# Two mixture-of-experts layers: every token through all eight experts, or the chosen pairs sorted by expert into blocks

## What was changed

Each expert layer becomes three stages with a barrier between them. Routing normalises all tokens, picks two experts for each, counts the position of each of the 8192 pairs inside its expert's region of a DRAM array, and writes each pair's normalised row there, with the pair's number in a further column: 64 scatters of 128 rows. Zero rows pad the regions to whole blocks of 512. The blocks stage takes 23 blocks (16 full ones and up to 7 partly filled), each with rows and split weights loaded from DRAM by a block number held in a table; it transposes the rows, does the same 24 matmuls as before, transposes the result back and scatters it by pair number to another DRAM array, four scatters of 128 rows per block. The combine stage reads the two rows of each token, weights and adds them, normalises and adds to x. The setup of the state-space layer moves: its loads into the constants' block, its arithmetic to the end of the first layer's routing. Each expert's weights are packed in two parts and stored to DRAM during that routing.

```diff
-STEPS = E * FC
+TOP = 2
+PAIRS_ALL = TOP * TILES * P
+NB = PAIRS_ALL // CW + E - 1
+REGION = TILES * P // CW + 1
+PAD_BLOCKS = NB - PAIRS_ALL // CW
...
+XROW = D + 4
+W1H, W1L, W2H, W2L, BIAS, WROW = 0, F, 2 * F, 3 * F, 4 * F, 4 * F + 8
...
+XBUFS, WBUFS, ZBUFS, OBUFS = 8, 4, 3, 4
...
+    m.xg = nc.dram_tensor("moe_xg", ((E * REGION + PAD_BLOCKS) * CW, XROW), FP32, kind="Internal").ap()
+    m.z = nc.dram_tensor("moe_z", (PAIRS_ALL + (E + PAD_BLOCKS) * CW, D), FP32, kind="Internal").ap()
+    m.wpack = nc.dram_tensor("moe_wpack", (E, P, WROW), FP32, kind="Internal").ap()
...
+def load_block_weights(m, t, engine, b):
+    e = engine.value_load(t.tab[0:1, NB + b:NB + b + 1], min_val=0, max_val=E - 1)
+    engine.dma_start(t.w[:, b % WBUFS, :].bitcast(FP32), m.wpack[ds(e, 1)].rearrange("n p w -> (n p) w")).then_inc(m.w_in[b % WBUFS], 16)
...
+def moe_route(nc, k, layer, t):
...
+                        sp.wait_ge(m.pack_ready, e + 1)
+                        sp.dma_start(m.wpack[e], m.pack[:, e % RAW, :].bitcast(FP32)).then_inc(m.packed[e % RAW], 16)
...
+                sp.wait_ge(m.tab_ready, 2 * (layer + 1))
...
+                for b in range(WBUFS):
+                    load_block_weights(m, t, sp, b)
+                for e in range(E):
+                    at = sp.value_load(t.tab[0:1, 2 * NB + e:2 * NB + e + 1], min_val=0, max_val=((E - 1) * REGION + REGION - 1) * CW)
+                    sp.dma_start(m.xg[ds(at, CW), :].rearrange("(p t) d -> p t d", p=P), pad[:, e, :, :]).then_inc(m.padded, 16)
+                sp.wait_ge(m.scattered, 16 * TOP * TILES * (layer + 1))
...
+                    for i in range(CT):
+                        done = nc.tensor.matmul(lgp[:, i * E:(i + 1) * E], xt[:, c % 2, i * P:(i + 1) * P], m.gw[:, :],
+                                                start=True, stop=True)
+                    done.then_inc(m.logit_done, 1)
+                def before_me(c):
...
+                    out = pre[:, 0:CT * E].rearrange("p (t e) -> p t e", e=E)
+                    nc.tensor.matmul(out, m.before[:, :], kept[:, c % 2, :, :], start=True, stop=False)
+                    for i in range(CT - 1):
+                        rest = CT - 1 - i
+                        nc.tensor.matmul(out[:, i + 1:, :], m.ones[:, :],
+                                         kept[:, c % 2, i, :].unsqueeze(1).broadcast_to([P, rest, E]), start=False, stop=False)
+                    nc.tensor.matmul(out, m.ones[:, :], cum[:, c, :].unsqueeze(1).broadcast_to([P, CT, E]),
...
+                    for i in range(CT * c, CT * c + CT):
+                        done = nc.scalar.activation(rows[:, 0, i, 0:D], k.x[:, i, :], ACT.Identity, scale=rstd[:, i:i + 1],
+                                                    bias=shift[:, i:i + 1])
...
+                def select(c):
...
+                    ch = Chain(dve, m.dve_sel, 13 * (base + c))
+                    ch.link(nc.vector.tensor_tensor(a, lgp[:, 0:CT * E].rearrange("p (t e) -> p t e", e=E),
+                                                    m.gate_b[:, :].unsqueeze(1).broadcast_to([P, CT, E]), ALU.add))
+                    ch.link(nc.vector.tensor_scalar(a, a, 1.0 / TEMP, None, ALU.mult))
+                    for j, value in enumerate((a, b)):
+                        ch.link(nc.vector.tensor_reduce(tops[:, j, tiles], value, AX.X, ALU.max))
+                        ch.link(nc.vector.tensor_tensor(ties, value, over_tiles(tops[:, j, tiles]), ALU.is_equal))
+                        ch.link(nc.vector.tensor_tensor(picks, ties, m.prefer[:, :].unsqueeze(1).broadcast_to([P, CT, E]), ALU.mult))
+                        ch.link(nc.vector.tensor_reduce(best[:, u, :], picks, AX.X, ALU.max))
+                        ch.link(nc.vector.tensor_tensor(one[:, u, j, :, :], picks, over_tiles(best[:, u, :]), ALU.is_equal))
+                        if j == 0:
+                            ch.link(nc.vector.scalar_tensor_tensor(b, one[:, u, 0, :, :], FAR, a, ALU.mult, ALU.add))
+                    assert ch.n == 13
+                    nc.vector.tensor_tensor(kept[:, u, :, :], one[:, u, 0, :, :], one[:, u, 1, :, :], ALU.add).then_inc(m.kp_ready, 1)
...
+                def positions(c):
...
+                    nc.vector.tensor_reduce(where[:, :, tiles], part[:, u, :, :, :], AX.X, ALU.add).then_inc(m.dve_pos, 1)
+                    dve.wait_ge(m.dve_pos, n + 3)
+                    nc.vector.tensor_copy(idx[:, :, tiles], where[:, :, tiles]).then_inc(m.idx_ready, 1)
...
+                for c in range(CHUNKS):
+                    if c + 1 < CHUNKS:
+                        scale(c + 1)
+                    select(c)
+                    running(c)
+                    if c + 2 < CHUNKS:
+                        moments(c + 2)
+                    positions(c)
+                    if layer == 0:
+                        weight_lo(c)
+                tables()
+                gates()
+                if layer == 0:
+                    ssm_setup_vector(nc, k, dve, ssm_tp)
...
-                def spread_gate(c, u, e):
...
-                    nc.tensor.matmul(pbp[:, :], m.sel[:, e, :], pth[:, u, :], start=True, stop=False)
-                    nc.tensor.matmul(pbp[:, :], m.sel[:, e, :], ptl[:, u, :], start=False, stop=True).then_inc(m.pbp_ready, 1)
...
-                def gated(c, e):
...
-                    nc.vector.scalar_tensor_tensor(prod[:, e % 2, :], op[:, e % 2, :], m.b2_t[:, e:e + 1], pb[:, e % PB_BUFS, :],
-                                                   ALU.add, ALU.mult).then_inc(m.prod_ready, 1)
...
-                def add_expert(c, u, e):
...
-                        nc.gpsimd.tensor_tensor(acc[:, u, :], acc[:, u, :], prod[:, e % 2, :], ALU.add).then_inc(m.acc_done, 1)
...
+                for c in range(CHUNKS):
+                    pool.wait_ge(m.rows_ready, base + c + 1)
+                    pool.wait_ge(m.idx_ready, base + c + 1)
+                    for i in range(CT * c, CT * c + CT):
+                        for j in range(TOP):
+                            nc.gpsimd.indirect_dma_start(m.xg[:, :], bass.IndirectOffsetOnAxis(ap=idx[:, j, i:i + 1], axis=0),
+                                                         rows[:, j, i, :], None).then_inc(m.scattered, 16)
+                pool.wait_ge(m.scattered, 16 * TOP * TILES * (layer + 1))
+
+def moe_blocks(nc, k, layer, t):
...
+                def load_rows(b):
...
+                    if b >= XBUFS:
+                        sp.wait_ge(m.xin_done, g - XBUFS + 1)
+                        sp.wait_ge(m.returned[(b - XBUFS) % OBUFS], CT * loaded(b - XBUFS, OBUFS))
+                    at = sp.value_load(t.tab[0:1, b:b + 1], min_val=0, max_val=E * REGION + PAD_BLOCKS - 1)
+                    sp.dma_start(xb[:, b % XBUFS, :, :], blocks[ds(at, 1)].rearrange("n p t d -> (n p) t d")).then_inc(m.x_in[b % XBUFS], 16)
...
+                for b in range(WBUFS, NB):
+                    g = g0 + b
+                    load_rows(b)
+                    if b >= WBUFS:
+                        sp.wait_ge(m.down_done, FC * (g - WBUFS + 1))
+                        sp.wait_ge(m.osb_ready, g - WBUFS + 1)
+                        load_block_weights(m, t, sp, b)
...
+                turn_in(0)
+                for s in range(FC * NB + LAG):
+                    b, f = divmod(s, FC)
+                    if f == AT_IN and b + 1 < NB:
+                        turn_in(b + 1)
+                    if f == AT_OUT and b >= 2:
+                        turn_out(b - 2)
+                    if b < NB:
+                        up_part(b, f)
+                    if s >= LAG:
+                        down_part(*divmod(s - LAG, FC))
...
+                    if f not in HI_ON_DVE:
+                        nc.scalar.activation(hh[:, i, :], bank, ACT.Gelu, bias=bias)
+                    nc.scalar.activation(h[:, i, :], bank, ACT.Gelu, bias=bias).then_inc(m.h_ready, 1)
...
+                    nc.scalar.activation(osb[:, b % 2, :], op[:, b % 2, :], ACT.Identity,
+                                         bias=t.w[:, b % WBUFS, :].bitcast(FP32)[:, BIAS + FC:BIAS + FC + 1]).then_inc(m.osb_ready, 1)
...
+                def rows(b):
+                    g = g0 + b
+                    dve.wait_ge(m.ot_done, g + 1)
+                    if b >= OBUFS:
+                        dve.wait_ge(m.returned[b % OBUFS], CT * loaded(b - OBUFS, OBUFS))
+                    nc.vector.tensor_copy(orow[:, b % OBUFS, :, :], tout[:, :].rearrange("p (t d) -> p t d", d=D))\
...
+                for b in range(NB):
+                    pool.wait_ge(m.orow_ready, g0 + b + 1)
+                    for i in range(CT):
+                        nc.gpsimd.indirect_dma_start(m.z[:, :], bass.IndirectOffsetOnAxis(ap=xb[:, b % XBUFS, i, D:D + 1].bitcast(INT32), axis=0),
+                                                     orow[:, b % OBUFS, i, :], None).then_inc(m.returned[b % OBUFS], 16)
...
+def moe_combine(nc, k, layer, t):
...
```

(197 more changed lines are left out.)

885 lines of the change are left out of this document (446 added, 439 removed).

## The program it belongs to

```python
x = L0_attn_hidden                                   # (16, 256, 128)
x = x + 0.5 * moe(layernorm(x), ...)                 # changed
x = x + ssm(layernorm(x), ...)                       # its setup is moved
x = x + 0.5 * moe(layernorm(x), ...)                 # changed
...                                                  # three further layers

def moe(x, gate_w, gate_b, w1, b1, w2, b2, ln_g, ln_b):   # D, F, E = 128, 512, 8
    logits = (x @ gate_w + gate_b) / 0.9
    keep = top 2 of the 8 logits of each token
    gate_probs = softmax(where(keep, logits, -inf))
    h = gelu(einsum('bsd,edf->bsef', x, w1) + b1)
    expert_out = einsum('bsef,efd->bsed', h, w2) + b2
    out = einsum('bse,bsed->bsd', gate_probs, expert_out)
    return layernorm(out) * ln_g + ln_b
```

## Baseline

| | |
|---|---|
| median of three runs | 2177.01 us |
| the profiled execution, its own time | 2177.97 us |
| its span in the trace | 2176.2 us |
| TensorE (matmul) busy | 1728.0 us, 79% |
| VectorE busy | 1665.9 us, 77% |
| ScalarE busy | 1061.9 us, 49% |
| GpSimd busy | 946.8 us, 44% |
| bytes moved by DMA | 15.58 MB, 7 GB/s |

### Profiler output for the unedited kernel

How to read it: one execution, slowest core, us unless ns; L and a number is a source line. 1 busy time by engine, 2 the same in 40 slices (tenths; PEclk the granted TensorE clock), 3 DMA queues, 4 the chain that set the end, 5 groups by cost and what they waited for, 6 DMA issues and landing times. The chain is left out here.

```text
span 2176.2 us, 28482 instructions
## 1 busy us (share of the span) xinstructions
PE 1728.0 (79%) x8994; PEld 1327.3 (61%) x8994; DVE 1665.9 (77%) x2586; ACT 1061.9 (49%) x1951; POOL 946.8 (44%) x625
## 2 busy tenths in 40 slices
PE   2999999995788878886999999992665768885665
PEld 2767676674666666664776766771444368884344
DVE  3888877775777787764788778874896599994995
ACT  1866666663555555543766666671332511111332
POOL 2244433334333343311344434432464188882564
PEclk9999999997788798876999999995887789997887
DMA  3100000000000000000000000000000001111001
GB/s 83 54 1 1 1 0 1 0 1 0 1 1 0 0 0 0 0 1 0 1 1 1 0 1 0 0 1 10 1 0 7 0 1 20 19 19 20 1 0 39
DMA packets 37993, 15.58 MB, mean 7 GB/s; under 512 B 20512, under 2 KB 35728, under 8 KB 37904
## 3 DMA queue, kind: packets, MB, share of 16 engines
q1 hardware_dynamic: 35824, 14.54, 2.7%
q10 hardware_dynamic: 2080, 0.02, 0.1%
HBM read 10.36 MB, written 4.19 MB: 7 GB/s over the span
## 5 line engine op out<-in xcount | busy, mean ns | idle before, releaser
L471 DVE TENSOR_TENSOR moe_hl<-moe_h,moe_hh 128x512 fp32r<-128x512 f32 x512 | 415.2, 823 | 165.3 <-ACT moe_h L379 158.6
L378 ACT ACTIVATE moe_hh<-moe_up,moe_bias_t 128x512 fp32r<-128x512 f32 x384 | 266.6, 694 | 260.5 <-PE moe_up L303 247.7
L379 ACT ACTIVATE moe_h<-moe_up,moe_bias_t 128x512 f32<-128x512 f32 x512 | 344.3, 692 | 29.2 <-PE moe_up L303 28.8
L575 POOL TENSOR_TENSOR moe_acc<-moe_acc,moe_prod 128x512 f32<-128x512 f32 x96 | 134.4, 1400 | 272.8 <-DVE moe_prod L479 269.9
L301 PE MATMUL moe_up<-moe_xth,moe_w1h 128*128 128x512 f32 x512 | 225.5, 440 | 0.0
L302 PE MATMUL moe_up<-moe_xtl,moe_w1h 128*128 128x512 f32 x512 | 209.2, 409 | 0.0
L314 PE MATMUL moe_op<-moe_hl,moe_w2h 128*128 128x512 f32 x512 | 207.7, 406 | 0.0
L303 PE MATMUL moe_up<-moe_xth,moe_w1l 128*128 128x512 f32 x512 | 207.2, 405 | 0.0
L313 PE MATMUL moe_op<-moe_hh,moe_w2h 128*128 128x512 f32 x512 | 207.0, 404 | 0.0
L315 PE MATMUL moe_op<-moe_hh,moe_w2l 128*128 128x512 f32 x512 | 206.5, 403 | 0.0
L1818 POOL TENSOR_TENSOR attn_v<-attn_e,attn_qkvw 128x1536 f32<-128x1536 f32 (+1 forms) x32 | 136.9, 4298 | 31.8 <-ACT attn_e L1875 19.1
(11 more groups left out here) (307 smaller groups left out, 4275.2 us busy)
## 6 DMA issues: line engine op xcount, KB each, us to landing
moe_raw_w<-in_L_ffn_w_dram SPq DMA_DIRECT2D x16, 256.0 KB, 3.0
scratch<-attn_ow SPq DMA_DIRECT2D x64, 32.0 KB, 1.7
attn_back<-scratch SPq DMA_DIRECT2D x8, 256.0 KB, 2.8
out_dram<-const_x SPq DMA_DIRECT2D x1, 2048.0 KB, 8.7
ssm_setup_rows<-in_L_attn_W_in_dram SPq DMA_DIRECT2D x6, 128.0 KB
attn_p_wq<-in_L_attn_w_qkvw_dram SPq DMA_DIRECT2D x1, 256.0 KB, 2.4
fp_setup_w<-in_L_ffn_w_down_dram SPq DMA_DIRECT2D x1, 176.0 KB, 2.4
ssm_setup_wo_rows<-in_L_attn_W_out_dram SPq DMA_DIRECT2D x1, 128.0 KB
```

Source lines behind the costliest of these rows:

```text
L378: nc.scalar.activation(hh[:, b, :], up[:, bank, :], ACT.Gelu, bias=m.b1_t[:, s:s + 1])
L379: nc.scalar.activation(h[:, b, :], up[:, bank, :], ACT.Gelu, bias=m.b1_t[:, s:s + 1]).then_inc(m.h_ready, 1)
L471: nc.vector.tensor_tensor(hl[:, b, :], h[:, b, :], hh[:, b, :].bitcast(FP32), ALU.subtract)\
L575: nc.gpsimd.tensor_tensor(acc[:, u, :], acc[:, u, :], prod[:, e % 2, :], ALU.add).then_inc(m.acc_done, 1)
```

## Measured

The kernel now needs 15.2% less time.

The changed kernel took 1846.99 us (median of 4 runs, 1844.66 to 1849.86) against 2178.25 us for the kernel before, measured again beside it: a ratio of 0.848 with a 95% interval of 0.846 to 0.850. The profiled execution took 1846.75 us with a span of 1845.0 us, 331.2 us less than the span before.

What follows compares the result with a forecast made beforehand. TensorE was taken to set the pace in the expert layers. Each layer falls from 500 to 345 us; 2177 less 310 and 12 is 1855, leaned to 1845 us for cheaper scatters, range 1785 to 1930.

Steps and rivals of the forecast that it cites:

- a lean towards cheaper scatters: Final adjustment of the forecast: leaning slightly to the cheap side for scatters took the total from 1855 to 1845 us.
- routing: First new serial stage of each expert layer: 110 us, with 90 for 64 scatters, 12 of lead and 8 for loads.
- blocks: Middle stage of each expert layer: 23 passes, 175 us, plus 15 to fill and drain the pipeline, 190 in all.
- barriers and combining: End of each expert layer: combining 40 us, from 8 chunks of about 4 us and a start, plus barriers 5.
- A pass at 7.6 us: TensorE's pass over 512 tokens in the expert layers: old 7.3 us, gate work out, eight transposes in, giving 7.6.
- the ring between VectorE and ScalarE: Combine stage: sum, scale, normalise and weigh wait for each other; opening this was forecast to save 14 us over 16 chunks.
- Scatters at 1.4 us: GpSimd's cost per scatter, taken from a tiny operation's 1.39 us: 90 us for 64 in routing, 129 for 92 in blocks.
- The strongest way to the other side: Scatters cost far more, passing the old 500 us a layer at 2.7 us each; slower overall had chance 0.05.
- The setup under the scatters, 12 us earlier: State-space setup moves under the first layer's routing scatters, so that layer starts some 12 us earlier.
- The clock, left inside the range: Fewer busy stretches of TensorE may cost a little clock or give it back; no size given, covered by the range.

## Looking back

### Why the time was as predicted, and which terms were not

1845 us was predicted, and 1847 came. The main cause of the gain is the number of passes: each expert layer does 23 passes of 512 rows instead of 64, and a pass costs TensorE 6.4 us in the sorted form. With the passes put back to 64 and all else of the change kept, the kernel took 2367 us, against 1849 with 23 and 2182 for the kernel before. So 82 passes fewer give 518 us, and the rest of the change, sorting and joining included, takes 185 us of it back. The direction and the mechanism were right. The sum was close because errors in its terms offset each other, and part of that is luck: the terms gave 1855 us, and the 10 us from there to 1845 were a lean towards cheaper scatters that no term backed in that size. For the second layer:

| term | predicted | measured |
|---|---|---|
| routing | 110 | 103.2 (823.4 to 926.6) |
| blocks | 190 | 159.7 (926.6 to 1086.3) |
| barriers and combining | 45 | 69.0 (1086.3 to 1155.3) |
| sum | 345 | 331.9 |

**A pass at 7.6 us: the step that failed.** The prediction took the old 7.3 us, dropped the gate and added eight transposes. Measured are 91 steps of 1.602 us from 931.8 to 1077.6, 6.41 us a pass, so 27 us a layer too much. Most of it lies in the 7.3, a mean of 380 us in which routing and norms of the neighbouring chunks were mixed in. The starts of TensorE's passes in the kernel before show it, timeline:

```profile
287.47 0.50 PE L301 MATMUL moe_up<-moe_xth,moe_w1h 128*128 128x512 f32 x1
...
293.90 0.50 PE L301 MATMUL moe_up<-moe_xth,moe_w1h 128*128 128x512 f32 x1
...
322.26 0.50 PE L301 MATMUL moe_up<-moe_xth,moe_w1h 128*128 128x512 f32 x1
...
330.37 0.60 PE L278 MATMUL moe_tp<-const_ident,moe_gates 128*8 128x128 f32 x4 [2.26 <-DVE moe_gates L456]
...
331.56 0.56 PE L301 MATMUL moe_up<-moe_xth,moe_w1h 128*128 128x512 f32 x1
```

The pass from 287.47 to 293.90 holds its 24 matmuls and the gate's two and takes 6.43 us; the one from 322.26 to 331.56 takes 9.30, since TensorE waits in it for the next chunk's gates. The eight passes of a chunk come to 58.5 us where eight clean ones are 51.4: 0.88 us a pass of other work and of waiting for it, which the prediction paid for again as routing and combine stages of their own. The remaining 0.3 us is the exchange of gate for transposes. The prediction's 7.6 implies 1.3 us for the transposes, from the 0.66 us of busy time of a group of four, and so 1.0 for the gate. Measured by starts, a clean pass takes 6.43 us before and 6.45 after, so the exchange costs next to nothing. The gate itself is worth less than 1.0: leaving its two matmuls and the copy out of the old kernel took 77 us off, 0.60 us for each of 128 passes (0.86 on a clean pass, 6.43 against 5.57). Six matmuls and a group of transposes in the changed kernel, timeline:

```profile
1002.08 0.40 PE L629 MATMUL ffn_up<-ffn_xth,moe_w 128*128 128x512 f32 x1
...
1002.32 0.40 PE L630 MATMUL ffn_up<-ffn_xtl,moe_w 128*128 128x512 f32 x1
1002.55 0.40 PE L631 MATMUL ffn_up<-ffn_xth,moe_w 128*128 128x512 f32 x1
1002.78 0.40 PE L640 MATMUL ffn_op<-ffn_hh,moe_w 128*128 128x512 f32 x1
...
1003.02 0.39 PE L641 MATMUL ffn_op<-ffn_hl,moe_w 128*128 128x512 f32 x1
...
1003.25 0.40 PE L642 MATMUL ffn_op<-ffn_hh,moe_w 128*128 128x512 f32 x1
1003.48 0.60 PE L607 MATMUL ffn_tin<-const_ident,ffn_xb 128*128 128x128 f32 x4
...
1003.84 0.48 PE L629 MATMUL ffn_up<-ffn_xth,moe_w 128*128 128x512 f32 x1
1004.15 0.40 PE L630 MATMUL ffn_up<-ffn_xtl,moe_w 128*128 128x512 f32 x1
```

The starts are 0.233 us apart, a group of four transposes takes 0.36, and the matmul behind it 0.31. 24 matmuls and two groups are thus 6.47 us, against 6.45 from pass to pass: read by starts, TensorE's instructions one behind the other fill the pass, which the 380 us mean could not say.

**Combining at 40 us and barriers at 5: also mis-sized, the other way.** The timeline at the end of the second layer's blocks:

```profile
1085.64 0.69 DVE L717 COPY ffn_orow<-ffn_tout 128x512 f32<-128x512 f32 x1 [2.82 <-PE ffn_tout L616]
...
1095.75 0.96 POOL L736 DMA_INDIRECT moe_z<-ffn_orow,ffn_xb  x1 [0.30 <-issue]
1106.09 25.11 SPq L763 DMA_DIRECT2D join_z<-moe_z  x8
1110.11 1.28 ACT L772 ACTIVATE join_part<-join_z,moe_gates 128x128 f32<-128x128 f32 x4 [25.22 <-DMA join_z<-moe_z]
```

GpSimd is 10 us behind when the last rows are ready, then 9.4 us go by until the first load of the combine stage is issued, and 4.0 until it has landed. That is 24 us in which no chunk is combined, where the prediction had a start inside 40 and 5 for barriers. What fills the 9.4 us is not separated by any run here. The eight chunks then take 45.2 us, 5.3 apart, where about 4 was said. Opening the ring between VectorE and ScalarE by swapping two calls took 8.5 us off the kernel, by 0.61 of these 1.3 us a chunk, so nearly half of the excess was the order of the calls.

**Scatters at 1.4 us: right as a bound, in truth 1.26.** The end of routing in the second layer, timeline:

```profile
916.62 0.96 POOL L554 DMA_INDIRECT moe_xg<-route_rows,route_idx  x1 [0.30 <-issue]
917.88 0.96 POOL L554 DMA_INDIRECT moe_xg<-route_rows,route_idx  x1 [0.30 <-issue]
926.60 4.76 SPq L587 DMA_DIRECT2D ffn_xb<-moe_xg  x5
```

0.96 us busy and 0.30 us to the next make 1.26; 64 of them are 81 us of the 103. In front of them lie 14.8 us until the first indices are there (12 were said) and behind them 7.8 until the first rows are loaded (8 were said). Whether GpSimd or VectorE holds routing was left open by the prediction; it is GpSimd. VectorE had written the last indices by 889.1, 66 us after it began (56 were said), and the scatters ran 30 us longer. With each scatter issued twice the kernel took 146 us more. The pace is GpSimd's issue and not the writing of the rows: it was 1.26 us while the DMA engines were busy for 0.14 of the time, before 889 us, and for 0.69, behind it. The strongest way to the other side, scatters at 2.7 us or more, was off by a factor of two. The Trainium skill, in DMA: Bandwidth & Descriptors, section "Anatomy of one DMA", puts most of a fixed 2.0 us per GpSimd-issued transfer on waiting for the last byte to be confirmed, not on setup. The trace agrees that landing is latency and not pace: in the blocks stage a result's scatter landed 2.2 to 5.7 us after its issue (median 3.4, more than the page's figure), and the next one left 1.26 us behind it. But the issue itself, 0.96 us of GpSimd, is what a row of 64 pays.

**The setup under the scatters, 12 us earlier: about 8.** With its arithmetic put ahead again the kernel took 8.3 us more. Routing starts at 19.7 instead of 29.4, 9.7 us earlier than the old layer began, and the arithmetic hides behind scatters as said: VectorE does it from 97 to 105 us, and the scatters run to 118.

**The clock, left inside the range.** The granted clock averaged 0.81 against 0.87. At the end of the state-space layer it fell from 1.00 (790 to 800 us, TensorE busy for 8.2 of 10 us) to 0.50 (810 to 818, busy for 4.5 of 8), and it stayed there through the second layer's routing (TensorE busy for 40.6 of 59 us) and to 936; from 931 to 936, with the first matmuls of the passes, it was busy for 4.2 of 5 us, and the clock was 0.97 from 936 to 945 and 1.00 from 945 to 1075. It was 0.50 again in combining. GpSimd's scatters hold routing, and TensorE has no part in combining, so the low clock costs little there. The state-space layer took 2.4 us more and the layers behind 1.4; no run here tells the clock's part of those.

### What to carry to other kernels

A mean cost per unit read from a fused loop contains the work fused into it; when a change pulls that work out into its own stages, price the unit by the spacing of instruction starts where nothing else is mixed in (6.43 us a pass, where the mean was 7.3), or the work is counted twice. A serial stage of scatters costs issue pace times count and then a tail: here 10 us of backlog and 13 us until the next stage had data. A total that comes out right is no proof of its terms: here 30 us too much in one stage and 24 too little in the next met.

### What the hardware showed that was not expected

A GpSimd scatter of 128 rows is issued about every 1.26 us, at a DMA share of 0.14 as at 0.69, and also where each was issued twice. In the block stage a scatter was busy 1122 ns on the mean, against 983 in routing; the medians are alike (962 and 959 ns), so some are much longer, up to 1482, and no run separates why.

In the combine stage with two calls swapped, VectorE's add of two tiles of 128x512 took 1.42 us where it had taken 0.66, and an operation on 128x4 took 1.02 us where it had taken 0.16; it ended within 0.03 us of the GpSimd tensor operation beside it, which had itself taken 1.59 us in place of 1.26. The Trainium skill, in SBUF — State Buffer, section "SBUF: two separate sides", says that VectorE with two inputs from SBUF and a GpSimd operation that reads SBUF hold a shared port pair in turn, the loser blocked for the whole instruction. By that rule such operations come out one after the other, and the end of the 128x4 operation agrees with it; the add ended 0.54 us after a GpSimd operation that had been under way when it began, a little under the 0.66 that it takes alone.

In the kernel with 64 passes a layer, weights of 1028 KB and rows of 264 KB were loaded for each pass of 6.4 us and the results scattered back, 245 GB/s over 370 us at a DMA share of 0.70, and TensorE was not late for it once in that stretch: it was busy for 370.00 of 370.00 us.
